# Delta rows loaded in three parts by channel, and a quarter of two decay multiplies on VectorE, in a state-space scan

**Profiler page.** One profiled execution on the slowest core, in us unless ns is written; L12 is line 12 of the kernel. 1 busy time (PEld: TensorE's weight loads), 2 busy tenths in 40 slices (PEclk: granted clock), 3 DMA queues, 4 the chain that ended last, 5 costly groups with the idle time before them and its releaser, 6 DMA issues. The chain is left out here.

```text
span 8082.0 us, 167874 instructions
## 1 busy us (share of the span) xinstructions
PE 6186.8 (77%) x49521; PEld 3618.1 (45%) x49521; DVE 5841.6 (72%) x7479; ACT 4780.4 (59%) x11257; POOL 6182.6 (76%) x2676
## 2 busy tenths in 40 slices
PE   5777777777777777777777777777777777769979
PEld 3444444444444444444444444444444444436645
DVE  5777777777777777777777777777777777743358
ACT  4666666666666666666666666666666666523322
POOL 5888988888888888888888888888888888800000
PEclk9888888888888888888888888888888888865569
DMA  2222222222222222222222222222232222210000
GB/s 84 50 50 49 51 49 49 50 49 50 49 49 51 49 49 50 50 49 50 62 62 61 61 62 61 61 61 62 61 73 61 61 60 62 47 35 0 0 2 15
DMA packets 1373122, 406.12 MB, mean 50 GB/s; under 512 B 1219954, under 2 KB 1308245, under 8 KB 1371494
## 3 DMA queue, kind: packets, MB, share of 16 engines
q1 hardware_dynamic: 1372261, 395.07, 21.5%
HBM read 273.33 MB, written 121.48 MB: 49 GB/s over the span
## 5 line engine op out<-in xcount | busy, mean ns | idle before, releaser
L339 POOL TENSOR_TENSOR h<-h 128x1024 f32<-128x1024 f32 x2624 | 6129.1, 2370 | 861.4 <-DVE h L396 776.9
L508 ACT ACTIVATE h<-psD 128x480 f32<-128x480 f32 (+1 forms) x6312 | 3491.0, 592 | 2098.7 <-PE psD L598 1978.5
L396 DVE TENSOR_TENSOR h<-h,psX 128x1024 f32<-128x1024 f32 x2630 | 3187.2, 1220 | 1103.4 <-POOL h L339 556.6
L598 PE MATMUL psD<-row,al 128*128 128x160 bf16 x16832 | 2114.1, 250 | 1268.2 <-ACT h L508 678.5
L598 PEld LDWEIGHTS psD<-row,al 128*128 128x128 bf16 x16832 | 1381.4, 105 | 1853.2 <-ACT h L508 1066.9
L610 PE MATMUL psC<-h,cz 128*32 128x320 f32 x16832 | 1714.6, 482 | 5.7 <-DVE h L396 4.0
L392 DVE TENSOR_TENSOR psX<-psX,bt 128x1024 f32<-128x1024 f32 x1315 | 1611.0, 1225 | 24.7 <-PE psX L541 24.4
L541 PE MATMUL psX<-rdx,sel 128*128 128x256 bf16 x5260 | 841.4, 282 | 414.8 <-DVE h L396 305.2
L538 PE MATMUL psX<-ua,ub 128*128 128x256 bf16 x5260 | 957.2, 310 | 8.4 <-DVE h L396 4.2
L538 PEld LDWEIGHTS psX<-ua,ub 128*128 128x128 bf16 x5260 | 594.9, 152 | 710.4 <-issue 479.8
L541 PEld LDWEIGHTS psX<-rdx,sel 128*128 128x128 bf16 x5260 | 409.8, 97 | 1065.7 <-issue 846.9
(11 more groups left out here) (135 smaller groups left out, 4592.7 us busy)
## 6 DMA issues: line engine op xcount, KB each, us to landing
row<-ud SPq DMA_DIRECT2D x789, 120.0 KB
ub<-ubd SPq DMA_DIRECT2D x526, 90.0 KB
ua<-uad SPq DMA_DIRECT2D x2104, 22.5 KB
ud<-d SPq DMA_DIRECT2D x526, 60.0 KB, 1.9
y<-ysb SPq DMA_DIRECT2D x1315, 16.0 KB, 2.5
yld<-y SPq DMA_DIRECT2D x450, 40.0 KB
ubd<-d SPq DMA_DIRECT2D x263, 60.0 KB, 4.9
ux<-d SPq DMA_DIRECT2D x263, 60.0 KB, 4.6
```

The source lines that it names most:

```text
L339: nc.gpsimd.tensor_tensor(now, now, before, ALU.mult).then_inc(S["s_u"], 1)
L396: nc.vector.tensor_tensor(now, now, new, ALU.add).then_inc(S["s_h"], 1)
L508: nc.scalar.activation(hb[ke][:, :, :, :, e0:e0 + ne].rearrange("p a t x e -> p (a t x) e"), psD[i % 2][:, 0:ne * COLS].rearrange("p (e c) ...
L598: last = nc.tensor.matmul(psD[i % 2][:, v * COLS:(v + 1) * COLS], al[:, 16 * q + j + v, :], row[k][:, j + v, :], start=True, stop=True)
```

**Starting point.**

| | before |
|---|---|
| median of 3 runs | 8097.52 us (8094.93 to 8108.56) |
| profiled execution | 8083.83 us, span 8082.0 us |
| granted TensorE clock, mean of the span | 0.854 |
| busy: TensorE matmul | 6186.8 us (77%) |
| busy: GpSimd | 6182.6 us (76%) |
| busy: VectorE | 5841.6 us (72%) |
| busy: ScalarE | 4780.4 us (59%) |
| DMA | 406.12 MB, mean 50 GB/s |

**Computes.**

```python
A = -jnp.exp(A_log)
dbc = jnp.einsum('ble,ce->blc', x, W_dbc)
delta, Bm, Cm = jnp.split(dbc, [DT_RANK, DT_RANK + N_STATE], axis=-1)
delta = jax.nn.softplus(jnp.einsum('blr,er->ble', delta, W_dt) + b_dt)
dA = jnp.exp(delta[..., None] * A)
dBx = (delta * x)[..., None] * Bm[:, :, None, :]
def combine(c1, c2):
    a1, h1 = c1
    a2, h2 = c2
    return (a1 * a2, h1 * a2 + h2)
_, hs = jax.lax.associative_scan(combine, (dA, dBx), axis=1)
y = jnp.einsum('blen,bln->ble', hs, Cm)
return y + Dp * x
```

**Patch.** Three things are altered.

- `row` is loaded in three transfers that each take a range of channels (0 to 2, 3 to 8, 9 to 15) for all limbs, where each took one limb for all channels. Each part has a semaphore of its own per buffer; TensorE waits for a part at steps 0, 4 and 12, where its channels are first read. The order of limbs over the 72 rows changes with it, and so does the order in which the limbs of A are laid out (`c // 3` for `c % 3`).
- At half-steps 2 and 8 GpSimd multiplies three quarters of the half-step's elements, and VectorE the last quarter (`decay_quarter`), right behind its add of the half-step two before. VectorE's add waits for both.
- The products of half-step 2 stand at TensorE's step 3, behind the z and B matmuls of step 2, where they stood at step 2 ahead of them.

```diff
--- before.py
+++ after.py
@@ -23,11 +23,13 @@
 GROUPS = [(q, (0, 3, 6, 9, 12, 14)[m], (3, 3, 3, 3, 2, 2)[m]) for m in range(6) for q in range(4)]
 STEPS = len(GROUPS)
 LIMB9 = range(9)
+SHARED = (2, 8)
+ROW_PARTS, ROW_STEPS = ((0, 3), (3, 9), (9, 16)), (0, 4, 12)
 YG = 4
 
 C_STEP, Z_STEP, TR_STEP = 0, 2, 23
 CZ_STEP, ZA_STEP, ZL_STEP, DT_STEP, P0_STEP, P1_STEP = 1, 3, 4, 8, 9, 12
-DX_STEPS = (0, 2, 5, 7, 10, 12, 15, 17, 20)
+DX_STEPS = (0, 3, 5, 7, 10, 12, 15, 17, 20)
 Y_STEPS = (1, 4, 6, 9, 11, 14, 16, 19)
 EV_STEPS = (5, 10, 15, 21)
 DL_SLOT, R1_SLOT, P2_SLOT = 2, 4, 5
@@ -104,14 +106,14 @@
 
         S = {n: sem(n) for n in (
             "s_const s_w0 s_w1 s_ea s_at s_as s_az s_ai s_al s_wb s_xq s_ud s_ux s_rdx0 s_rdx1 s_bt s_m s_dt s_q0 s_q1 s_q2 s_ua s_xt0 s_xt1 s_xt2 s_yl s_xp s_tr s_xo s_xs s_xin s_x1s s_zb s_za s_rz s_zl s_dl s_dd s_p0 "
-            "s_r1 s_p1 s_p2 s_us s_row0 s_row1 s_um0 s_um1 s_cp s_cz s_db s_exp s_dxb s_u s_h s_c s_ev s_y").split()}
-        s_row, s_um = [S["s_row0"], S["s_row1"]], [S["s_um0"], S["s_um1"]]
+            "s_r1 s_p1 s_p2 s_us s_row00 s_row01 s_row02 s_row10 s_row11 s_row12 s_um0 s_um1 s_cp s_cz s_db s_exp s_dxb s_u s_v s_h s_c s_ev s_y").split()}
+        s_um = [S["s_um0"], S["s_um1"]]
+        s_row = [[S["s_row00"], S["s_row01"], S["s_row02"]], [S["s_row10"], S["s_row11"], S["s_row12"]]]
         s_rdx = [S["s_rdx0"], S["s_rdx1"]]
         s_xt = [S["s_xt0"], S["s_xt1"], S["s_xt2"]]
         block = ctx.enter_context(nc.Block())
         NCONST = 8 * 16
         ZEROED = 7
-        ROWS = 3 * 16
         PRODUCTS = 10 * 16
         Z, B_, C_ = 0, 1, 2
 
@@ -183,7 +185,7 @@
                     for b in range(2):
                         at0 = (8 * c + 4 * b) * HALF * 128 + 64 * b
                         dst = alz[l, at0:at0 + 4 * 80 * 128].rearrange("(q r n) -> q r n", q=4, n=128)[:, 0:16, 0:HALF]
-                        sp.dma_start(dst, as3[:, l, c % 3, :]).then_inc(S["s_ai"], 16)
+                        sp.dma_start(dst, as3[:, l, c // 3, :]).then_inc(S["s_ai"], 16)
 
             def limbs_of_A(l):
                 sp.wait_ge(S["s_ai"], 18 * 16 * (3 if l else 1))
@@ -236,9 +238,10 @@
                 sp.dma_start(ubd[k].rearrange("l x n g -> n (l x) g"), d3[:, 3].rearrange("p l (x g) -> p (l x) g", x=4)).then_inc(S["s_us"], 16)
                 sp.dma_start(ux[k].rearrange("l n x -> n l x"), d3[:, 2]).then_inc(S["s_ux"], 16)
                 sp.wait_ge(S["s_ud"], there)
-                for j in range(3):
-                    src = ud[k, j].rearrange("(g e) x -> g (e x)", e=16).unsqueeze(0).broadcast_to([3, 8, 16 * COLS])
-                    sp.dma_start(row[k][24 * j:24 * j + 24, :, :], src).then_inc(s_row[k], 16)
+                for r in range(3):
+                    e0, e1 = ROW_PARTS[r]
+                    src = ud[k].rearrange("j (g e) x -> (j g) e x", e=16)[:, e0:e1, :].rearrange("r e x -> r (e x)").unsqueeze(0).broadcast_to([3, 24, (e1 - e0) * COLS])
+                    sp.dma_start(row[k][0:72, e0:e1, :], src).then_inc(s_row[k][r], 16)
                 sp.wait_ge(S["s_q2"], c + 1)
                 sp.dma_start(uad[k].rearrange("b l x g e -> (x g) (b l) e"), u3[:].rearrange("r b l e -> r (b l) e")).then_inc(S["s_ua"], 16)
 
@@ -327,9 +330,10 @@
                     return
                 for s in range(SLOTS):
                     t, f = s // 2, s % 2
-                    now = half_step(hb[k], t, f).rearrange("p x a e -> p x (a e)")
+                    mine = 3 if s in SHARED else 4
+                    now = half_step(hb[k], t, f)[:, 0:mine].rearrange("p x a e -> p x (a e)")
                     before = half_step(hb[(k + 2) % 3], T - 1, f) if t == 0 else half_step(hb[k], t - 1, f)
-                    before = before.rearrange("p x a e -> p x (a e)")
+                    before = before[:, 0:mine].rearrange("p x a e -> p x (a e)")
                     if s == 0:
                         pool.wait_ge(S["s_exp"], p * STEPS + STEPS)
                     if t == 0 and p0 in FIRST:
@@ -371,6 +375,11 @@
             def values():
                 return psS[:, limbed].rearrange("p (q x) -> p q x", q=4)
 
+            def decay_quarter(p, p0, k, s):
+                t = s // 2
+                wait(dve, S["s_h"], p * SLOTS + (s - 1), p0 * SLOTS + s - 1)
+                nc.vector.tensor_tensor(hb[k][:, 3, t, :, :], hb[k][:, 3, t, :, :], hb[k][:, 3, t - 1, :, :], ALU.mult).then_inc(S["s_v"], 1)
+
             def period(p, k, ls, p0):
                 c, c0, l2 = p + 2, p0 + 2, ls[3]
                 kx = c0 % 3
@@ -393,7 +402,11 @@
                             new = psX[:, s % 2].rearrange("p c (e x a) -> p x a (c e)", x=4, a=4)
                             dve.wait_ge(S["s_m"], p * T + (t + 1))
                         dve.wait_ge(S["s_u"], n)
+                        if s in SHARED:
+                            dve.wait_ge(S["s_v"], p * len(SHARED) + (SHARED.index(s) + 1))
                         nc.vector.tensor_tensor(now, now, new, ALU.add).then_inc(S["s_h"], 1)
+                        if s + 2 in SHARED:
+                            decay_quarter(p, p0, k, s + 2)
                     if s == SLOTS - 1 and ls[4]:
 
                         l4, n4, c4 = ls[4], p + (3 - FIRST[1]), p0 + 3 - FIRST[1]
@@ -488,7 +501,8 @@
 
                         act.wait_ge(S["s_dt"], c + 1)
                         if c0 > 0:
-                            act.wait_ge(s_row[(c0 - 1) % 2], halves(c - 1, c0 - 1) * ROWS)
+                            for r in range(3):
+                                act.wait_ge(s_row[(c0 - 1) % 2][r], halves(c - 1, c0 - 1) * 16)
                             act.wait_ge(S["s_us"], c * 16)
                             act.wait_ge(S["s_ud"], c * 32)
                             act.wait_ge(S["s_ux"], c * 16)
@@ -588,8 +602,9 @@
 
             def delta_broadcast(c, c0, i, l):
                 (q, j, ne), k = GROUPS[i], c0 % 2
+                if i in ROW_STEPS:
+                    pe.wait_ge(s_row[k][ROW_STEPS.index(i)], halves(c, c0) * 16)
                 if i == 0:
-                    pe.wait_ge(s_row[k], halves(c, c0) * ROWS)
                     if c0 in FIRST:
                         pe.wait_ge(S["s_al"], 16 * (l + 1))
                 if c0 > 0 or i >= 2:
```

**Effect.** Run time went down by 4.7%.

| | before | after |
|---|---|---|
| median | 8100.91 us (4 runs) | 7720.9 us (7719.06 to 7722.67, 4 runs) |
| ratio | | 0.953, 95% interval [0.9514, 0.9547] |
| span of the profiled execution | 8082.0 us | 7720.0 us |
| granted TensorE clock, mean of the span | 0.854 | 0.884 |

The changed kernel is 4.7% faster. The time lies in the predicted range, but the gain is 380 us where about 580 were forecast.

A forecast was written before the change was run, and what follows sets the result against it. The prediction took a loop of waits, not a busy engine, to set the scan period. Savings of 405 us (layer 0) and 180 us (layers 1 and 2) gave 8097 - 585 = 7512, stated as 7520 us, range 7380 to 7760.

The forecast's parts named there:

- a loop of waits sets the period and no busy engine: Scan loop, 266 us from 3000 us: GpSimd idles 27.7 us for VectorE's adds, TensorE waits 19.9 us for delta rows.
- the first broadcasts can go after 3 of 16 channels: Head of each period on TensorE: the first part lands well before TensorE is ready, so 2.44 us of idling vanish.
- an estimated 0.3 us each: VectorE's two short multiplies a period, estimated from its 1.22 us adds, were to fall in idle time.
- 1.2 us off GpSimd's work: GpSimd's multiplies: two quarters of 2.37 us, 1.2 us together, leave it each period.
- VectorE's extra multiply as a danger: Slower case: it stalls GpSimd on the same SBUF tile, add 2 comes late; +0.8 us in 263 periods, 8300 us; slower 0.04.
- The next limit, 23.6 us taken as 23.9: Chain over two periods: 1.35 add, 0.7 products, 22.3 exponentials, 22.8 GpSimd; 47.15 / 2 = 23.6 us a period.
- the 0.32 us before GpSimd's next chunk: Kernel before: GpSimd was read as starting its next chunk 0.32 us after ScalarE's last exponential, at 3034.87.
- Savings of 2.7 us a period in layer 0 and 1.6 in layers 1 and 2: Whole scan: 150 periods of layer 0 save 405 us, 113 periods of layers 1 and 2 some 180 us.
- ScalarE's wait of 2.3 us a period for xin: Layers 1 and 2: ScalarE waits about 2.3 us a period for xin from VectorE, which the rows do not shorten.
- about 1 us earlier: TensorE's z runs before one product group, about 1 us earlier on the path that VectorE waits for.

**Why the prediction was right, and where it was too high.**

The gain came from TensorE starting the delta broadcasts on the first three of `row`'s 16 channels. Without VectorE's quarters the kernel gained 7.5%, and 6.1 points of that went when TensorE waited for all channels. The quarters, which VectorE took over from GpSimd's multiplies of half-steps 2 and 8, gave 2.8 points back, which leaves the 4.7%.

**What bound the kernel: right.** The prediction said that a loop of waits sets the period and no busy engine, with TensorE's wait for the delta rows as the part that can go. With the three-part row load alone the kernel took 7494.9 us against 8084.9 (ratio 0.9274 [0.9258, 0.929]). Over the whole span the matmuls and weight loads of TensorE's broadcasts were idle 634.7 us for the row load (269 times) before, and 60.9 us (16 times) after.

**That the first broadcasts can go after 3 of 16 channels: right, and the main cause of the gain.** With the same transfers, but TensorE waiting for all three parts at its first step, the kernel took 7940.1 us (ratio 0.986) against 7479.1 us (0.9252) with the waits in parts, both without VectorE's quarters. The broadcasts waited 2.39 us again. The last part comes 9.2 us after the first issue, no sooner than before (8.8 us); it is merely not needed until step 12.

**VectorE's quarter at "an estimated 0.3 us each", in idle time: wrong, and this is the step that made the forecast too high.** The prediction took VectorE's multiply of 256 elements for a quarter of its 1.22 us add. It takes 1.22 us each, twice a period. The sum also took 1.2 us off GpSimd's work; 2 x 0.36 = 0.72 us came off. Behind each quarter VectorE's next multiply and add came late, and GpSimd idled 0.8 us before half-steps 3 and 9, so 1.6 us went for 0.72. TensorE's products waited for the same late adds, and the broadcasts and ScalarE's exponentials behind them. Without the quarters the kernel took 7479.1 us (ratio 0.9252) where the change as made has 0.953. They cost 2.8% of the time of before, some 225 us. The forecast of 7520 us missed by 201 us, so this is about all of it.

**Why the quarter is slow.** It reads two operands from SBUF while GpSimd reads SBUF too. With one operand in PSUM, the same size and place, it took 0.42 us in place of 1.22, GpSimd's partner multiply 1.83 in place of 2.01, and the kernel 7491.9 us (ratio 0.9266). With two SBUF operands but GpSimd idle, at the start of layer 0, it took 0.42 us as well. In a steady period it started at 3007.98 us, GpSimd's running multiply ended at 3008.95, and the quarter at 3009.23: it sat behind GpSimd's instruction, and GpSimd's next, the three quarters, took 2.00 us in place of 1.83. This is no single case: of the 526 quarters 508 started beside a running multiply of GpSimd, and all of these ended 0.28 to 0.29 us behind it; the 18 others took 0.42 us. By the Trainium skill, SBUF — State Buffer, section Who interferes with whom, a VectorE instruction with two SBUF inputs and a GpSimd instruction that reads SBUF exclude each other, and the later one waits until the first is through. The trace agrees: 0.42 us free against 1.22 us behind a 2.37 us multiply, and where the quarter came first, 0.05 us ahead, GpSimd's multiply took 2.05 us. Both instructions worked on the tile `h`; whether another tile would have kept them apart, no run shows.

The prediction did name VectorE's extra multiply as a danger, but as one that stalls GpSimd and by 0.8 us a period together with a late add. The instruction that mostly waited was VectorE's, because 508 times in 526 it was issued while GpSimd was in the middle of one; and GpSimd then paid through VectorE's late adds.

**The next limit, 23.6 us taken as 23.9: right for a kernel whose quarters are free.** The prediction chained three stretches over two periods: from GpSimd's last multiply over an add and the products to the next broadcast (2.05 us), from there over the 24 exponentials to GpSimd's next chunk (22.3), and the ten multiplies (22.8), 47.15 us together. With the quarter's operand in PSUM the three took 2.29, 21.86 and 23.09 us, 47.24 together, and a period 23.61 us, of which GpSimd waited 0.54 us for the last exponential. In the change as made they took 1.93, 23.42 and 24.27 us, 49.62 together: the quarters lengthened both the multiplies and the stretch of the exponentials. Without quarters a period took 23.7 us, now because GpSimd's ten multiplies fill it but for 0.4 us. So sharing GpSimd's work had little to win even when free. The change as made has 24.80 us. These are undisturbed periods; over all of layer 0 a period took 24.04 us with the operand in PSUM, 23.95 without quarters and 25.13 in the change as made. One reading of the prediction was off, without effect on its sum: the 0.32 us before GpSimd's next chunk are its idle time, and the last exponential ended 0.16 us before that chunk (3034.71 and 3034.87).

**Savings of 2.7 us a period in layer 0 and 1.6 in layers 1 and 2: too high in both, most of all in layer 0.** Layer 0 ran from the memset at 70.2 us to that at 4047.8 before, and from 66.2 to 3835.6 after: 26.5 and 25.1 us for each of 150 periods, 1.4 us saved. The rest of the scan, up to the last multiply, ran from 4047.8 to 7064.4 and from 3835.6 to 6702.0: 26.7 and 25.4 us for each of 113, 1.3 us saved. Without the quarters the savings were 2.6 and 1.9 us, so the prediction was near in layer 0 and too low in the others. Its reason for less there, ScalarE's wait of 2.3 us a period for xin, held: 24.3 us in ten waits from 5500 to 5750 us without the quarters. And there the rows still bind now and then: without the quarters the broadcasts waited for them 59 times in layers 1 and 2 (from 3700 us on), and 3 times in layer 0 (60 to 3650 us).

**The products of half-step 2 behind z, "about 1 us earlier": no part of the gain that could be measured.** With the order put back the kernel took 7494.9 us against 7479.1, and the intervals of the ratios overlap ([0.9258, 0.929] and [0.9235, 0.9269]). With the order put back, VectorE waited for z 3.2 us in 240, three times, where it was 20.3 us in 266, ten times, before: once the rows come early, z hardly binds. The order may be behind the 1.4% that stayed when TensorE waited for all parts, for in that kernel, with late rows and the new order, VectorE's wait for z was 1.5 us in 266; but the order was not timed alone there.

**The quarters alone.** With VectorE's quarters, but the row load and the step order of before, the kernel took 8070.3 us against 8084.9 (ratio 0.9983 [0.9971, 0.9994]): while the rows bind, neither the work taken from GpSimd nor the 2.4 us put on VectorE counts for much. Their cost shows only when the first limit is gone.

**What to carry to other kernels.**

Where a load is waited for at the head of a stage, order it by when its parts are read, and wait in parts: no byte has to come sooner. Before a slice of work is moved from GpSimd to VectorE, look at where its operands lie; in this kernel, with both in SBUF, it queued behind GpSimd's own instruction, and a quarter cost as much as a whole add. Its row in a profile shows no idle time; it shows only in a duration too long for its shape. Time the parts of a combined change one by one: here one part gave 7.3 to 7.5% and another took 2.8 points back.

**What the runs showed of the hardware.**

- VectorE's 128x256 f32 multiply with both operands in SBUF: 0.42 us while GpSimd was idle (18 times), 1.22 us on average while it multiplied from SBUF. All 508 that met a running multiply ended 0.28 to 0.29 us behind its end. With one operand in PSUM: 0.42 us beside the same GpSimd work.
- GpSimd's 128x768 f32 multiply took 1.83 us beside a quarter that read PSUM, and 2.01 us beside one that read only SBUF. At the start of layer 0, where VectorE's quarter had begun 0.05 us ahead of it, it took 2.05 us.
- The mean granted TensorE clock rose from 0.854 to 0.884 as the row wait went. In a stretch of a steady layer 0 it was 0.88 before and 0.93 after. How much of the gain this is was not parted. One stretch says little: from the first broadcast to GpSimd's next chunk the median in layer 0 (chunks 10 to 139) was 21.7 us with the wait for all parts (mean clock of the span 0.843) and 21.6 us with the waits in parts (0.886), both without the quarters.
